# One attention and mixture-of-experts layer: the final pass's additions on VectorE two groups late, the last batch's second half routed at once, second counts in the other bank

## The diff under test

VectorE does the whole addition of group g - 2 in the step of group g, and GpSimd none. ScalarE normalises two tiles at each of two places in place of four at one. The y buffers are six (two more in memory that is free by then), `t_scale` and the bias have three buffers. The pass begins at place 10 and has 11 groups beside the held chunks. In the last batch, routing of the second half stands at places 69 to 72 (before: 70 to 76), and its sends' places and the index computation are earlier; in the other batches its counts are at 76 (before: 74). The second half's counts are in bank 7, those of the first half stay in bank 6.

```diff
-        TX, TY = 6, 4
+        TX, TY = 6, 6
...
-        counts = bank[6][:, 0:2 * GT * 2 * E]
+        counts = [bank[6 + pair][:, 0:2 * GT * 2 * E] for pair in range(2)]
...
-        LAST0 = 8
-        IN_HELD = min((2 * FM * HELD - LAST0) // 2, NG - 1)
+        LAST0 = 10
+        BESIDE = min((2 * FM * HELD - LAST0) // 2, NG - 1)
...
-        for pair, places in enumerate(((59, 59, 61, 62, 63), (70, 72, 74, 75, 76))):
+        ending = [list(now) for now in timetable]
+        for pair, places, table in ((0, (59, 59, 61, 62, 63), timetable), (0, (59, 59, 61, 62, 63), ending),
+                                    (1, (70, 72, 76, 77, 78), timetable), (1, (69, 69, 71, 72, 72), ending)):
             for name, at in zip(("r_top", "r_next", "u_count", "u_slot", "u_place"), places):
-                timetable[at].append((name, pair))
-        for q, at in enumerate((65, 69, 84, 88)):
-            for t in range(GT):
-                timetable[at + t].append((f"u_send{t}", q))
+                table[at].append((name, pair))
+        for firsts, table in (((65, 69, 84, 88), timetable), ((64, 68, 73, 77), ending)):
+            for q, at in enumerate(firsts):
+                for t in range(GT):
+                    table[at + t].append((f"u_send{t}", q))
...
-        INDEX_AT = 21
+        INDEX_AT = 17
...
             for g in range(NG):
                 sp.wait_ge(t_ok, g + 1)
-                sp.wait_ge(t_okp, g + 1)
...
-                v.tensor_tensor(t_scale[g % 2], veA[:, :], mhalf[:, :], ALU.pow).then_inc(t_rstd, 1)
-                if g > 0:
-                    last_add(v, pool, g - 1, POOL_TILES, t_okp)
-            last_add(v, pool, NG - 1, POOL_TILES, t_okp)
+                v.tensor_tensor(t_scale[g % 3], veA[:, :], mhalf[:, :], ALU.pow).then_inc(t_rstd, 1)
...
-                    if k == 0 and q != 1:
-                        pe.wait_ge(r_read, OPEN + b * 2 - (1 if q == 0 else 0))
+                    if k == 1 and q == 2:
+                        pe.wait_ge(r_read, OPEN + b * 2)
...
-                        pe.wait_ge(xtlo_ok, OPEN + (b + 1) * (2 * GB) + 3)
-                t_.matmul(counts, earlier[:, :], oh[:, :, :, :].rearrange("p t c e -> p (t c e)"),
+                        pe.wait_ge(xtlo_ok, OPEN + (b + 1) * (2 * GB) + 4)
+                    pe.wait_ge(lg_ok, OPEN + b * GB + GB)
+                t_.matmul(counts[pair], earlier[:, :], oh[:, :, :, :].rearrange("p t c e -> p (t c e)"),
...
+            def last_add(g):
+                dve.wait_ge(t_x[g % TX], 16 * (g // TX + 1))
+                dve.wait_ge(t_act, g + 1)
+                x, y = flat4(last_x[g % TX]), flat4(last_y[g % TY])
+                v.tensor_tensor(x, x, y, ALU.add).then_inc(t_ok, 1)
+
+            def last_step(g, part):
+                if part == 0:
+                    last_stats(g)
+                else:
+                    if g > 1:
+                        last_add(g - 2)
+                    last_bias(g)
...
+            for g in range(BESIDE, NG):
+                for part in range(2):
+                    last_step(g, part)
+            for g in (NG - 2, NG - 1):
+                last_add(g)
```

More of the change, by code:

```diff
@@ L124, in sandwich_kernel @@
         wqk = sb("wqk", [P, KC, D])
-        wvT = sb("wvT", [P, KC, D])
-        wo = sb("wo", [P, KC, D])
+        wvo = sb("wvo", [P, 2, KC, D])
+        wvT, wo = wvo[:, 0, :, :], wvo[:, 1, :, :]
         wr = sb("wr", [P, KC, E])
@@ L166, in sandwich_kernel @@
         stage_later = [flat4(xin[:, 0, :, :]), flat4(xin[:, 1, :, :]), flat4(xn[:, :, :])]
-        TX, TY = 6, 4
+        TX, TY = 6, 6
         last_x = [x2[:, 0, :, :], x2[:, 1, :, :], ln_o[:, :, :], by_tile(own[:, 0:GT * D]),
                   by_tile(rowsf[:, 0:GT * D]), by_tile(rowsf[:, GT * D:2 * GT * D])]
-        last_y = [xin[:, 0, :, :], xin[:, 1, :, :], xn[:, :, :], hr[:, :, :].rearrange("p k (t d) -> p (k t) d", d=D)]
+        last_y = [xin[:, 0, :, :], xin[:, 1, :, :], xn[:, :, :], hr[:, :, :].rearrange("p k (t d) -> p (k t) d", d=D),
+                  by_tile(early[:, 0:GT * D]), wvo[:, :, :, :].rearrange("p a k d -> p (a k) d")]
         st = sb("st", [P, GT, 6])
@@ L174, in sandwich_kernel @@
         rstd = sb("rstd", [P, GT])
-        nbias = sb("nbias", [P, GT])
-        t_scale = [sb(f"t_scale{k}", [P, GT])[:, :] for k in range(2)]
+        t_scale = [sb(f"t_scale{k}", [P, GT])[:, :] for k in range(3)]
+        t_bias = [sb(f"t_bias{k}", [P, GT])[:, :] for k in range(3)]
         stB = sb("stB", [P, GT, 6])
@@ L219, in sandwich_kernel @@
         logits = bank[7][:, 0:GT * 8].rearrange("p (t e) -> p t e", e=8)[:, :, 0:E]
-        counts = bank[6][:, 0:2 * GT * 2 * E]
-        totals = bank[6][:, 2 * GT * 2 * E:(2 * GT + 1) * 2 * E]
+        counts = [bank[6 + pair][:, 0:2 * GT * 2 * E] for pair in range(2)]
+        totals = [bank[6 + pair][:, 2 * GT * 2 * E:(2 * GT + 1) * 2 * E] for pair in range(2)]
         pool_go = sem("pool_go")
@@ L309, in sandwich_kernel @@
         t_ok = sem("t_ok")
-        t_okp = sem("t_okp")
         t_sum = sem("t_sum")
@@ L379, in piece @@
                     stage[j % 3].rearrange("p (m d) -> p m d", d=D))
-        LAST0 = 8
-        IN_HELD = min((2 * FM * HELD - LAST0) // 2, NG - 1)
-        LAST_AT = [LAST0 + g * (2 * FM * HELD - LAST0) // IN_HELD for g in range(IN_HELD)]
+        LAST0 = 10
+        BESIDE = min((2 * FM * HELD - LAST0) // 2, NG - 1)
+        LAST_AT = [LAST0 + 2 * (g * (2 * FM * HELD - LAST0) // (2 * BESIDE)) for g in range(BESIDE)]
         PLACES = 2 * FM * GB
@@ L436, in attend @@
         def attend(steps, place, b):
-            for name, q in timetable[place]:
+            for name, q in (ending if isinstance(b, int) and b == B - 1 else timetable)[place]:
                 if name in steps:
                     steps[name](b, q)
-        INDEX_AT = 21
+        INDEX_AT = 17
         CLEAR_AT = range(15, 15 + 32 // CLEAR)
[L446 to L452, removed]
         block = ctx.enter_context(nc.Block())
@@ L996, in _, with last_norm @@
             routed_chunks(act_e, body_and_weights)
-            def last_norm(g):
-                act_e.wait_ge(t_nb, g + 1)
+            def last_norm(g, half):
+                if half == 0:
+                    act_e.wait_ge(t_nb, g + 1)
                 y = last_y[g % TY]
-                for t in range(GT):
+                for t in range(2 * half, 2 * half + 2):
                     ins = s.activation(y[:, t, :], y[:, t, :], ACT.Identity,
-                                       scale=t_scale[g % 2][:, t:t + 1], bias=nbias[:, t:t + 1])
-                ins.then_inc(t_act, 1)
+                                       scale=t_scale[g % 3][:, t:t + 1], bias=t_bias[g % 3][:, t:t + 1])
+                if half == 1:
+                    ins.then_inc(t_act, 1)
             def last_pass(place):
-                if place - 2 in LAST_AT:
-                    last_norm(LAST_AT.index(place - 2))
+                at = place - place % 2 - 2
+                if at in LAST_AT:
+                    last_norm(LAST_AT.index(at), place % 2)
             held_chunks(body, last_pass)
@@ L1011, in _ @@
             for g in range(sum(at + 2 < 2 * FM * HELD for at in LAST_AT), NG):
-                last_norm(g)
+                for half in range(2):
+                    last_norm(g, half)
         @block.tensor
@@ L1145, in u_count @@
                     rest = 2 * GT - s
-                    ins = t_.matmul(bank[6][:, (s + 1) * 2 * E:(2 * GT + 1) * 2 * E], onesb[:, :],
+                    ins = t_.matmul(bank[6 + pair][:, (s + 1) * 2 * E:(2 * GT + 1) * 2 * E], onesb[:, :],
                                     oh[:, s:s + 1, :, :].rearrange("p a c e -> p a (c e)").broadcast_to([P, rest, 2 * E]),
@@ L1424, in u_slot @@
                 dve.wait_ge(r_cnt, b * 2 + (pair + 1))
-                ch.link(v.tensor_tensor(place_of[:, :, :, :], counts.rearrange("p (t c e) -> p t c e", c=2, e=E), over_t,
+                ch.link(v.tensor_tensor(place_of[:, :, :, :], counts[pair].rearrange("p (t c e) -> p t c e", c=2, e=E), over_t,
                                         ALU.add))
-                ch.link(v.tensor_tensor(carry[:, :, :], carry[:, :, :], totals.rearrange("p (c e) -> p c e", e=E),
+                ch.link(v.tensor_tensor(carry[:, :, :], carry[:, :, :], totals[pair].rearrange("p (c e) -> p c e", e=E),
                                         ALU.add))
@@ L1576, in last_stats @@
                     dve.wait_ge(t_sum, g - FIRST + 1)
+                if g > 0:
+                    dve.wait_ge(t_nb, g)
                 stats(Chain(dve, t_chain, 2 * g), lambda t: y[:, t, :], st, mv)
@@ L1581, in last_bias @@
                 dve.wait_ge(t_rstd, g + 1)
-                v.scalar_tensor_tensor(out=nbias[:, :], in0=mv[:, :, 0], scalar=-1.0, in1=t_scale[g % 2],
+                v.scalar_tensor_tensor(out=t_bias[g % 3], in0=mv[:, :, 0], scalar=-1.0, in1=t_scale[g % 3],
```

(9 more changed lines are left out.)

## The computation

```python
x = x + LN(attn(LN(x)))       # attention over channels within a head: dh x dh logits
h = LN(x) * ln_g + ln_b
logits = h @ Wr               # top 2 of 7 experts, softmax gates
pos = cumulative count of each expert, first choices then second; keep = pos < CAPACITY
routed = sum over kept choices of gate * ((silu(xe @ W1) * (xe @ W3)) @ W2)
shared = silu(h @ W1s) * (h @ W3s) @ W2s
y = routed + shared
out = x + (y - mean(y)) / sqrt(var(y) + eps)
```

## The kernel as it stood

| what | value |
|---|---|
| time, median of 3 runs | 1248.09 us (1245.04 to 1250.51) |
| the profiled execution's own time | 1257.17 us |
| its span | 1255.4 us |
| TensorE matmul busy, share of span | 1105.5 us, 88% |
| VectorE busy | 692.2 us, 55% |
| ScalarE busy | 516.2 us, 41% |
| GpSimd busy | 413.1 us, 33% |
| 1180 to 1200 us: TensorE, VectorE, ScalarE, GpSimd busy | 14.37, 17.08, 11.09, 11.60 us |
| 1180 to 1200 us: share of the DMA engines' time, rate | 0.77, 270 GB/s |
| 1122 to 1149 us: TensorE busy | all 27 us |
| 1240 to 1256 us: TensorE, VectorE, ScalarE, GpSimd busy | 0.00, 5.58, 4.15, 4.95 us |

### One profiled run, no edit

The page is one execution under the profiler, slowest core; times in us unless marked ns, Lnnn a source line. Parts: engine busy times, 40 slices in busy tenths (PEclk is TensorE's granted clock), DMA queues, the critical chain, the costliest instruction groups (busy, mean ns, idle before and its releaser), DMA issues. The chain is left out here.

```text
span 1255.4 us, 20410 instructions
## 1 busy us (share of the span) xinstructions
PE 1105.5 (88%) x6744; PEld 1004.4 (80%) x6744; DVE 692.2 (55%) x1727; ACT 516.2 (41%) x913; POOL 413.1 (33%) x349
## 2 busy tenths in 40 slices
PE   3576989998989998989999995999999999999760
PEld 2365878887878887878888885999999999997650
DVE  5554764455763555764556641445455454464885
ACT  2323333443333344333344432545446455454543
POOL 3410543010543010444010554334343434113554
PEclk9767999999999999999999997999999999999995
DMA  4683323023323024323025425335244243164773
GB/s 157 230 311 118 115 92 115 1 88 133 110 93 118 2 85 136 106 93 116 7 76 182 131 85 167 75 76 138 40 119 108 51 126 71 26 183 152 243 257 129
DMA packets 85500, 146.30 MB, mean 117 GB/s; under 512 B 10516, under 2 KB 61848, under 8 KB 85408
## 3 DMA queue, kind: packets, MB, share of 16 engines
q1 hardware_dynamic: 69072, 117.69, 28.0%
q0 software_dynamic: 16336, 27.48, 8.7%
HBM read 76.34 MB, written 68.78 MB: 116 GB/s over the span
## 5 line engine op out<-in xcount | busy, mean ns | idle before, releaser
L1504 DVE TENSOR_TENSOR sb_act<-bank,sb_act 128x512 f32<-128x512 f32 (+2 forms) x240 | 148.6, 619 | 420.9 <-PE bank L1023 347.1
L1021 PE MATMUL bank<-sb_h_hi,sb_wup_lo 128*128 128x512 f32 (+2 forms) x960 | 357.1, 372 | 21.2 <-DVE sb_h_lo L1474 13.6
L1023 PE MATMUL bank<-sb_h_hi,sb_wup_hi 128*128 128x512 f32 (+2 forms) x960 | 354.5, 369 | 0.0
L1022 PE MATMUL bank<-sb_h_lo,sb_wup_hi 128*128 128x512 f32 (+2 forms) x960 | 354.0, 369 | 0.0
L948 ACT ACTIVATE sb_act<-bank 128x512 f32<-128x512 f32 (+2 forms) x240 | 129.8, 541 | 448.9 <-PE bank L1023 345.5
L1021 PE MATMUL bank<-sb_wdn_hi,sb_act_lo 128*128 128x256 f32 (+1 forms) x848 | 251.7, 297 | 27.8 <-DVE sb_act_lo L1480 25.8
L1023 PE MATMUL bank<-sb_wdn_hi,sb_act_hi 128*128 128x256 f32 (+1 forms) x848 | 241.1, 284 | 0.0
L1022 PE MATMUL bank<-sb_wdn_lo,sb_act_hi 128*128 128x256 f32 (+1 forms) x848 | 240.4, 283 | 0.0
L1021 PEld LDWEIGHTS bank<-sb_h_hi,sb_wup_lo 128*128 128x128 f32 x960 | 183.7, 191 | 40.1 <-issue 19.3
L1023 PEld LDWEIGHTS bank<-sb_h_hi,sb_wup_hi 128*128 128x128 f32 x960 | 183.6, 191 | 23.3
L1022 PEld LDWEIGHTS bank<-sb_h_lo,sb_wup_hi 128*128 128x128 f32 x960 | 184.1, 192 | 18.2
(11 more groups left out here) (191 smaller groups left out, 1391.8 us busy)
## 6 DMA issues: line engine op xcount, KB each, us to landing
sb_xin<-in_L_ffn_W_dram SPq DMA_DIRECT2D x28, 512.0 KB
sent_scratch<-sb_act SPq DMA_DIRECT2D x8, 1548.0 KB, 20.0
sb_xin<-in_L_attn_x_dram SPq DMA_DIRECT2D x16, 512.0 KB
sb_x<-in_L_attn_x_dram SPq DMA_DIRECT2D x16, 512.0 KB, 3.9
x_scratch<-sb_x SPq DMA_DIRECT2D x16, 512.0 KB, 3.9
hT_scratch<-sb_hr SPq DMA_DIRECT2D x16, 512.0 KB
sb_hfull<-hT_scratch SPq DMA_DIRECT2D x16, 512.0 KB
y_scratch<-sb_ysb SPq DMA_DIRECT2D x14, 512.0 KB, 4.5
```

The lines of the kernel that those rows point to most:

```text
L1021: t_.matmul(o, a_lo, b_hi, start=start, stop=False, skip_group_check=True)
L1022: t_.matmul(o, a_hi, b_lo, start=False, stop=False, skip_group_check=True)
L1023: return t_.matmul(o, a_hi, b_hi, start=False, stop=stop, skip_group_check=True)
L1504: v.tensor_tensor(act[:, m % 2, 0:c.w], bank[(4 if c.wide and m % 2 else 0) + 1][:, 0:c.w], act[:, m % 2, 0:c.w], ALU.mult).then_inc(act_o ...
```

## Timing with the edit

New time over old: 0.968, so faster.

The changed kernel takes 1209.12 us (median of 4 runs, 1204.41 to 1209.75) against 1248.18 us before (4 runs, 1245.04 to 1250.51). The ratio is 0.968, with a 95% interval of 0.965 to 0.971: 39 us less. The profiled execution after took 1209.31 us and its span is 1207.5 us. The profiled execution of before, at 1257.17 us, was some 9 us slower than the median of its kernel, so the two traces differ by 48 us where the kernels differ by 39; the table of stages further down shows where those 9 us sit.

The account below looks back on a forecast made before the run. The prediction took VectorE, not TensorE, to set the final pass's pace beside the chunks. It summed 14 us there, 7 in the tail and 5 at the hand-over to 26, kept 24, and forecast 1224 us, range 1215 to 1237.

Parts of the forecast that it names:

- The bias step is held by GpSimd's addition: Final pass beside the chunks: VectorE's 1.79 us bias step ends when GpSimd's 768-element addition ends, so that addition holds it.
- 14 us beside the chunks, 7 in the tail: Final pass: about 14 us less over eleven groups beside the feed-forward chunks, about 7 us less in the tail.
- Hand-over, about 5 us: From shared chunks to experts: earlier routing cuts TensorE's 10.6 us wait for the first gather by about 5 us.
- The moved counts: zero: Batches: the other bank for the second counts only moves waits within three batches, counted as zero.
- I keep 24 of 26, as transfers come closer to full: Whole sum: 24 of 26 us kept, as transfers ran at 0.77 of the engines' time and must go closer to full.
- The way in which the change could have failed: Final pass and batches: old period kept, longer tail, TensorE stalled by moved counts, 1256 us; slower given 0.03.

## Review

### Why the prediction was right in direction and too small

The forecast was 1224 us, 1215 to 1237; measured are 1209.12 us, 6 us below the range. That it would be clearly faster held. Of the 15 us between, some 8 are the moved counts, which the sum put at zero, 5 the final pass (26 us for 21), and 2 a deduction for the transfers. The main cause is the one named: with the final pass changed alone the kernel took 1222.05 us in place of 1249.04, 27 of the 39 us. The rest are the second half's counts in another bank of PSUM (8 us of the batches' time against three kernels with the old counts) and the shorter hand-over from the shared chunks to the experts (3 to 4 us).

1. "The bias step is held by GpSimd's addition" (VectorE's step on four elements a partition lasted 1.8 us): right. With GpSimd's additions moved to VectorE and nothing else changed the kernel took 1228.99 us, 20 us less, and the step fell from 1.8 to 0.15 us. The trace of before has a check of its own, in the tail (timeline):

```profile
1226.63 2.05 POOL L451 TENSOR_TENSOR sb_rows<-sb_rows,sb_hr 128x768 f32<-128x768 f32 x1 [2.81 <-ACT sb_hr L1001]
```

```profile
1226.94 1.76 DVE L1582 SCALAR_TENSOR_TENSOR sb_nbias<-sb_mv,sb_t_scale 128x4 f32<-128x4 f32 x1
```

The addition ends at 1228.68 us and the bias step at 1228.70. In a group beside the chunks, the addition starts at 1205.91 and the step at 1205.97, and they end at 1207.73 and 1207.76: whenever it starts, the four-element step ends with the addition. The Trainium skill, SBUF — State Buffer, in "Who interferes with whom", says that a VectorE instruction with two SBUF inputs contends with a GpSimd instruction that reads SBUF and that the later one is blocked until the first is done. These ends agree with it. Not every pair does, and there the measurement decides: where GpSimd's power had started first, a VectorE addition that started 0.08 to 0.56 us behind it kept its length, 0.41 to 0.43 or 1.22 to 1.23 us.

2. "14 us beside the chunks, 7 in the tail", the gain of the final pass: mis-sized, 21 us for a measured 22.5 and 3.4. The period, the time from one group to the next, was forecast at 4.7 us in place of 6.08, which over eleven groups makes 15 us and not the 14 that were written. It is 4.45: mainly, the 1024-element addition takes 1.14 us of VectorE's time, not its duration of 1.21, and the bias 0.07, not 0.2, because successive instructions overlap by about 0.08 us. The larger slip is in the count: before had twelve groups beside the chunks and after eleven, so one whole period of 6.1 us leaves this stretch. Only the tail's side of that exchange was reckoned with. There, the period was put at 3.6 to 4.8 us, with no wait for the power. The power had taken 1.02 to 1.14 us in the tail before; started 0.17 us behind VectorE's addition it takes 1.92, and 0.90 us of waiting is in each of the tail's five groups, two of which also hold a further addition of 1.23 us (period 5.5 us).

3. "Hand-over, about 5 us", by routing the last batch's second half earlier: right mechanism, a little large for a stage that became 3 to 4 us shorter. TensorE's wait for the first gather went from 10.6 us (11.2 and 11.7 in two other executions of that code) to 7.1; GpSimd's wait ahead of the sends from 7.4 to 2.7.

4. "The moved counts: zero", though the change took the second half's counts out of bank 6: this step failed. The sum had no row on the batches behind this term. TensorE stood 2.3 to 3.9 us at these counts in each of three batches, until VectorE had read the transposes out of bank 6, and behind some of these waits its granted clock was 0.50, the lower of its two levels, for some 3.5 us. With the counts in the other bank both the waits and these falls of the clock were gone, and the batches took 580.2 us against 588 to 590. The whole of it is kept only with the last batch routed early: with the counts alone changed, bank and place, the kernel took 1242.39 us, 6.7 us less, since the last batch's sends then come later and TensorE waits 16.9 us for the gather. The later place does not do it: with the same later places and the counts in bank 6, TensorE waited 4.0 us three times at the next transposes instead and the one run took 1258.35 us, some 7 us of that at the hand-over. The other bank at the old place was not run.

5. "I keep 24 of 26, as transfers come closer to full": not borne out. The DMA engines' share rose only from 0.67 to 0.77 beside the chunks, and no engine waited for a transfer there.

The way in which the change could have failed, transfers and a slower power that keep the old period, a longer tail, and stalls in the batches, came in one part only: the power was slowed by the long additions, in the tail, for 0.9 us a group.

Open: what ScalarE waited for in the one execution where the count wait was 3.9 us and not 2.3; why the clock fell behind some of the waits of 2.3 us and not behind others; and 4 of the 7.3 us that the earlier routing gave when made alone, 3.2 of which the profiled execution could not show, being that much above the median.

### What to carry to other kernels

When a tiny VectorE instruction lasts as long as a GpSimd instruction beside it, count the whole of it as a price of the GpSimd work: the larger addition on the nearly full engine was cheaper (1.14 us) than the hold it removed (1.7 us) and the wait it filled (0.57). When work moves between a stretch beside something and a tail, count the items on both sides. And a diff that moves a buffer to another bank is to be priced by a row, TensorE's waits at the line of its first matmul: in the trace of the kernel before that row has 11.5 us over three batches.

### What the runs showed of the hardware

GpSimd's power over four elements a partition takes 1.01 to 1.02 us when VectorE has no instruction running at its start. Where a VectorE subtraction or addition with both inputs in SBUF is running already, the power ends 0.86 to 0.91 us after that instruction ends. This holds for all sixteen powers of the final pass in each of the seven traces. Four of them, the first three from before and the last from after (timeline):

```profile
1222.81 1.02 POOL L818 TENSOR_TENSOR sb_t_scale<-sb_veA,sb_mhalf 128x4 f32<-128x4 f32 x1 [2.99 <-DVE sb_veA L1578]
...
1236.87 0.42 DVE L451 TENSOR_TENSOR sb_x<-sb_x,sb_xin 128x256 f32<-128x256 f32 x1
1237.03 1.14 POOL L818 TENSOR_TENSOR sb_t_scale<-sb_veA,sb_mhalf 128x4 f32<-128x4 f32 x1 [3.41 <-DVE sb_veA L1578]
```

```profile
1198.29 0.69 DVE L1480 TENSOR_TENSOR sb_act_lo<-sb_act,sb_act_hi 128x512 fp32r<-128x512 f32 x1
1198.35 1.51 POOL L818 TENSOR_TENSOR sb_t_scale<-sb_veA,sb_mhalf 128x4 f32<-128x4 f32 x1 [2.75 <-DVE sb_veA L1578]
```

```profile
1187.24 1.23 DVE L1584 TENSOR_TENSOR sb_rows<-sb_rows,sb_wvo 128x1024 f32<-128x1024 f32 x1
1187.41 1.92 POOL L808 TENSOR_TENSOR sb_t_scale<-sb_veA,sb_mhalf 128x4 f32<-128x4 f32 x1 [2.52 <-DVE sb_veA L1573]
```

The second ends 0.88 us after VectorE's addition, the third 0.88 and the fourth 0.86. So the 0.9 us a group that the tail lost goes with the order: the 1.23 us addition started 0.17 us ahead of the power. The other way round there was no hold. With GpSimd's additions moved to VectorE and nothing else changed, one power of the tail started 0.08 us ahead of the 1.23 us addition; it took 1.01 us and the addition kept its 1.23. Whether the tail gains by putting the power first in each group was not run.

The granted clock beside the chunks went from 0.93 to 0.99 as TensorE stood idle less (51.68 of 71.5 us busy, then 45.82 of 49), although the change does not touch TensorE's own work there.
